# Splitting a convolution into even and odd columns in the last part of a fused transform-and-convolution kernel

**Profiler page.** The page is one execution under the profiler, slowest core; times in us unless marked ns, Lnnn a source line. Parts: engine busy times, 40 slices in busy tenths (PEclk is TensorE's granted clock), DMA queues, the critical chain, the costliest instruction groups (busy, mean ns, idle before and its releaser), DMA issues.

```text
span 1801.4 us, 24942 instructions
## 1 busy us (share of the span) xinstructions
PE 1677.2 (93%) x8296; PEld 855.2 (47%) x8296; DVE 1323.8 (73%) x1807; ACT 1300.1 (72%) x1800; POOL 1305.7 (72%) x1116
## 2 busy tenths in 40 slices
PE   2989999988997799999999999999999999999998
PEld 1334444444454455555555555555555544444443
DVE  7687778889998999777789999778689744443111
ACT  1488888887888899777778998777778962224443
POOL 1477777777778998778777888878878884336563
PEclk8899999999998899999999999999999999999999
DMA  4122222278864246677743346777633369973432
GB/s 139 38 71 101 87 94 99 87 262 287 275 221 136 96 140 228 240 250 269 259 136 123 123 150 231 263 249 258 234 102 100 109 215 352 328 241 111 126 121 78
DMA packets 225487, 316.55 MB, mean 176 GB/s; under 512 B 17776, under 2 KB 159312, under 8 KB 225360
## 3 DMA queue, kind: packets, MB, share of 16 engines
q1 hardware_dynamic: 225360, 314.96, 51.7%
HBM read 179.77 MB, written 134.74 MB: 175 GB/s over the span
## 4 chain that ended last, share of the span: by engine, by line
PE 68%; DVE 14%; ACT 9%; issue 6%; POOL 2%; DMA 0%; ACTq 0%; SPq 0%
PE psum L1011 31%; PE psum L956 12%; PE psum L967 12%; PE psum L990 11%; ACT L508 3%; ACT Z L483 2%; DVE trf L747 2%; DVE pol L770 2%; DVE bst L581 1%; PE psum L978 1%; DVE Z L741 1%; ACT pol L508 1%; ACT sq L497 1%; ACT trf L509 1%; DVE sq L759 1%
## 5 line engine op out<-in xcount | busy, mean ns | idle before, releaser
L1011 PE MATMUL psum<-conv_in,convw 128*128 128x512 f16 x2880 | 641.6, 379 | 4.5 <-POOL conv_in L366 3.1
L1011 PEld LDWEIGHTS psum<-conv_in,convw 128*128 128x128 f16 x2880 | 277.7, 97 | 361.9 <-issue 35.3
L967 PE MATMUL psum<-Grow,split 128*128 128x512 f16 x1536 | 367.4, 391 | 53.0 <-DVE Z L741 45.9
L366 POOL TENSOR_TENSOR conv_in<-x1t,conv_in 128x520 f16<-128x520 f32 x192 | 249.1, 1325 | 79.7 <-ACT conv_in L521 79.7
L990 PE MATMUL psum<-Gcol,Z 128*128 128x254 f16 (+1 forms) x2208 | 277.6, 273 | 0.9 <-issue 0.9
L528 ACT ACTIVATE Gfull<-psum,gn 128x512 f32<-128x512 f32 x128 | 99.1, 774 | 242.4 <-PE psum L1011 177.6
L386 POOL TENSOR_TENSOR sq<-sq,pol 128x512 f32<-128x512 f32 x128 | 172.1, 1344 | 140.1 <-ACT sq L504 140.0
L967 PEld LDWEIGHTS psum<-Grow,split 128*128 128x128 f16 x1536 | 151.0, 101 | 247.3 <-issue 83.9
L956 PE MATMUL psum<-arena,mixw 128*128 128x512 f32 x512 | 240.4, 597 | 16.6 <-issue 15.8
L741 DVE TENSOR_TENSOR Z<-psum,Z 128x1024 f16<-128x1024 f32 x128 | 156.1, 1219 | 124.0 <-ACT Z L483 123.9
L990 PEld LDWEIGHTS psum<-Gcol,Z 128*128 128x128 f16 x2208 | 215.3, 98 | 64.4 <-issue 30.2
(11 more groups left out here) (159 smaller groups left out, 2458.3 us busy)
## 6 DMA issues: line engine op xcount, KB each, us to landing
pol_dram<-pol SPq DMA_DIRECT2D x128, 512.0 KB, 2.9
arena<-pol_dram SPq DMA_DIRECT2D x128, 512.0 KB, 5.5
x1t<-x_dram SPq DMA_DIRECT2D x64, 640.0 KB, 4.8
raw<-x SPq DMA_DIRECT2D x64, 512.0 KB, 4.3
arena<-x SPq DMA_DIRECT2D x128, 256.0 KB, 5.3
x_dram<-arena SPq DMA_DIRECT2D x256, 128.0 KB, 2.9
out<-Gfull SPq DMA_DIRECT2D x256, 128.0 KB, 2.2
Zmid<-Z SPq DMA_DIRECT2D x184, 2.0 KB
```

The source lines that it names most:

```text
L366: ins = G.tensor_tensor(conv_in[:, k % 2, 1, rows], x1t[:, k % 2, rows], conv_in[:, k % 2, 0, rows], ALU.subtract)
L967: ins = T.matmul(psum[:, f, :], split[:, k, xt, f, c, kb, :], Grow[:, gt, kb].rearrange("p i r -> p (i r)"), start=(kb, xt, gt) == terms[0 ...
L1011: ins = T.matmul(psum[:, 5 + n, :], convw[:, b % 2, wt, (0, 2, 1)[n], kx, :], conv_in[:, k % 2, xt, blocks, 4 - kx:4 - kx + W], start=(kx, ...
```

**Old kernel.**

| what | value |
|---|---|
| time, median of 3 runs | 1801.83 us (1801.65 to 1802.28) |
| the profiled execution | 1803.16 us, span 1801.4 us |
| TensorE matmul busy | 1677.2 us, 93% |
| VectorE busy | 1323.8 us, 73% |
| ScalarE busy | 1300.1 us, 72% |
| GpSimd busy | 1305.7 us, 72% |
| DMA | mean 176 GB/s over the span |

**Computes.**

```python
x = x + L0(gn(x))    # group norm; 2-D fractional Fourier transform; |Y| and angle(Y)/pi; 1x1 mixing
x = x + L1(gn(x))    # group norm; 5x5 convolution, 32 to 32 channels, reflect padding in image space

def _L1_conv_ref(x, weight):          # x (4, 32, 256, 256), weight (32, 32, 5, 5)
    xp = jnp.pad(x, ((0, 0), (0, 0), (p, p), (p, p)), mode='reflect')
    ...
    return out[:, :, p:-p, p:-p]
```

**Change tried.** From chunk 38 on, the same trade is made along columns as well. ScalarE normalises a chunk into an "odd columns" and an "even columns" part of one of three buffers in place of the one padded tile; VectorE forms the two column differences and then the row differences (GpSimd formed them before); ScalarE and GpSimd make the high and the low part in two pieces, the inner columns and the odd ones. TensorE then makes 3 by 3 accumulators from products with 256 columns: for each of three row terms 9, 9 and 6 products, where there were 15 with 512 columns. Sums of neighbouring taps are made once for each of the last two batches. The combination of the accumulators moves from ScalarE and VectorE (two activations, two additions) to one ScalarE activation and five VectorE additions. Loading and normalising are done one chunk (two steps) earlier than before, and the weights of the last batch are placed at another point of VectorE's order. Chunks 0 to 37 are as they were.

```diff
+    FAST = 38
+    HW, FW = WP // 2, 3 * (WP // 2) - 1
+    PITCH = FW + HW
...
+        def plain(k):
+            return k if k is not None and k < FAST else None
+
+        def fast_at(n, ago):
+
+            ks = [(chunk_at(n, ago - late), late > 0) for late in (2, 0)]
+            return [k for k, late in ks if k is not None and k >= FAST and (k % NCHUNK == 0) == late]
+
+
+        raw_flat = raw[:, :, :, :, :].rearrange("p s c k w -> p (s c k w)")
+        fastx = [raw_flat[:, at:at + 6 * PITCH].rearrange("p (k n) -> p k n", k=6) for at in (2 * NB * W, 2 * NB * W + 6 * PITCH - HW)]
+        fastx.append(trf[:, :, :, :, :].rearrange("p s j i w -> p (s j i w)")[:, 0:6 * PITCH].rearrange("p (k n) -> p k n", k=6))
+        fast_odd = split[:, :, :, :, :, :, :].rearrange("p a t f c k w -> p (a t f c k w)")[:, 0:24 * (HW - 1)]\
+            .rearrange("p (s t k n) -> p s t k n", s=2, t=2, k=6)
...
-                wait(sp, "xc_lo", k - 1)
+                if k - 2 >= FAST:
+                    sp.wait_ge(S["xc_n"], k - 1)
+                else:
+                    wait(sp, "xc_lo", k - 1)
...
+            def fast_lo(k):
+                pool.wait_ge(S["xc_hi"], k + 1)
+                for i in range(3):
+                    rows = slice(2 * i, 2 * i + 2)
+                    ins = G.tensor_tensor(conv_in[:, k % 2, 1, rows], fastx[(k - FAST) % 3][:, rows, 0:WP], conv_in[:, k % 2, 0, rows], ALU.subtract)
+                ins.then_inc(S["xc_lo"], 1)
+                pool.wait_ge(S["fx_hi"], k - FAST + 1)
+                for i in range(2):
+                    rows = slice(3 * i, 3 * i + 3)
+                    ins = G.tensor_tensor(fast_odd[:, k % 2, 1, rows], fastx[(k - FAST) % 3][:, rows, WP:FW], fast_odd[:, k % 2, 0, rows], ALU.subtract)
+                ins.then_inc(S["fx_lo"], 1)
+
+            def sum_taps(b):
+                pool.wait_ge(S["ws_raw"], b - (B - 3))
+                G.tensor_tensor(tap_sums(b), convw_raw[:, :, 2:KT:2, :], convw_raw[:, :, 1:KT:2, :], ALU.add).then_inc(S["ws_sum"], 1)
...
+            def normalise_fast(k):
+                b, buf, f = k // NCHUNK, x1t[:, k % 2, 0:CB], fastx[(k - FAST) % 3][:, 0:CB]
+                bias, scale = gn2[:, b % 2, 12:13], gn2[:, b % 2, 11:12]
+                act.wait_ge(S[f"xc_in{k % 2}"], loads(k, 2))
+                act.wait_ge(S["gn2_done"], b + 1)
+                act.wait_ge(S["fold_done"], NPAIRS - WIDE // 2)
+                act.wait_ge(S["ws_ready"], 1)
+                wait(act, "ang_done", NCH if k >= FAST + 2 else 0)
+                wait(act, "fx_lo", k - FAST - 2)
+                A.activation(f[:, :, 0:W // 2], buf[:, :, 1:1 + W:2], ACT.Identity, bias=bias, scale=scale)
+                A.activation(f[:, :, FW + 1:FW + 1 + W // 2], buf[:, :, 2:2 + W:2], ACT.Identity, bias=bias, scale=scale)
+                A.activation(f[:, :, HW - 2:HW], buf[:, :, W - 1:2:4 - W], ACT.Identity, bias=bias, scale=scale)
+                A.activation(f[:, :, FW:PITCH:HW - 1], buf[:, :, 2:W - 1:W - 4], ACT.Identity, bias=bias, scale=scale)\
+                    .then_inc(S["xc_n"], 1)
+
+            def fast_hi(k):
+                act.wait_ge(S["fx_dif"], k - FAST + 1)
+                act.wait_ge(S["s1_mm"], NCH)
+                act.wait_ge(S["cv_mm"], 3 * k - 3)
+                A.copy(conv_in[:, k % 2, 0], fastx[(k - FAST) % 3][:, :, 0:WP]).then_inc(S["xc_hi"], 1)
+                A.copy(fast_odd[:, k % 2, 0], fastx[(k - FAST) % 3][:, :, WP:FW]).then_inc(S["fx_hi"], 1)
+
+            def shared_out(k):
+                b = k // NCHUNK
+                act.wait_ge(S["cv_mm"], 3 * k + 1)
+                wait(act, "cv_free", 2 * k - 2)
+                A.activation(shared[:, k % 2], psum[:, 6, :], ACT.Identity, bias=gn2[:, b % 2, 8:9], scale=gn2[:, b % 2, 9:10])\
+                    .then_inc(S["fx_mid"], 1)
...
+            def fast_columns(k):
+                f, n = fastx[(k - FAST) % 3], k - FAST + 1
+                odd_columns, even = f[:, 0:CB, 0:HW], f[:, 0:CB, FW:PITCH]
+                dve.wait_ge(S["xc_n"], k + 1)
+                V.tensor_tensor(f[:, 0:CB, HW:WP], even, odd_columns, ALU.subtract)
+                V.tensor_tensor(f[:, 0:CB, WP:FW], even[:, :, 1:HW], odd_columns[:, :, 0:HW - 1], ALU.subtract).then_inc(S["fx_col"], 1)
+                dve.wait_ge(S["fx_col"], n)
+                V.tensor_tensor(f[:, 5, 0:FW], f[:, 2, 0:FW], f[:, 3, 0:FW], ALU.subtract).then_inc(S["fx_extra"], 1)
+                V.tensor_tensor(f[:, 0, 0:FW], f[:, 0, 0:FW], f[:, 1, 0:FW], ALU.subtract)
+                dve.wait_ge(S["fx_extra"], n)
+                V.tensor_tensor(f[:, 2:5:2, 0:FW], f[:, 2:5:2, 0:FW], f[:, 1:4:2, 0:FW], ALU.subtract).then_inc(S["fx_dif"], 1)
+
+            def fast_shared(k):
+                b, n = k // NCHUNK, k - FAST + 1
+                dve.wait_ge(S["fx_mid"], n)
+                both = shared[:, k % 2].rearrange("p (c n) -> p c n", c=2)
+                V.scalar_tensor_tensor(both, psum[:, 1:2, 0:W].to_broadcast([P, 2, W]), gn2[:, b % 2, 9:10], both,
+                                       ALU.mult, ALU.add).then_inc(S["fx_both"], 1)
+
+            def fast_rows(k, h):
+                b, n = k // NCHUNK, k - FAST + 1
+                dve.wait_ge(S["cv_mm"], 3 * k + 2 + h)
+                dve.wait_ge(S["fx_both"], n)
+                dve.wait_ge(S[f"cv_out{h}"], 32 * k)
+                to = outs[:, h].rearrange("p j (i c) -> p c j i", c=2)
+                own = psum[:, 5 + 2 * h, :].rearrange("p (c j i) -> p c j i", c=2, j=2)
+                half = psum[:, 2 + h:3 + h, 0:W].rearrange("p o (j i) -> p o j i", j=2).to_broadcast([P, 2, 2, W // 2])
+                V.scalar_tensor_tensor(to, own, gn2[:, b % 2, 9:10], shared[:, k % 2].rearrange("p (c j i) -> p c j i", c=2, j=2),
+                                       ALU.mult, ALU.add).then_inc(S["fx_side"], 1)
+                dve.wait_ge(S["fx_side"], 2 * n - 1 + h)
+                V.scalar_tensor_tensor(to, half, gn2[:, b % 2, 9:10], to, ALU.mult, ALU.add).then_inc(S["cv_free"], 1)
+
+            def sum_homes(b):
+                dve.wait_ge(S["fold_done"], NPAIRS - 4 - WIDE // 2)
+                wait(dve, "ang_done", NCH if b == B - 1 else 0)
+
+            def sum_weights(b):
+                g, to = gn2[:, b % 2], conv_sums(b)
+                dve.wait_ge(S["ws_sum"], b - (B - 3))
+                V.tensor_scalar(to[:, 0], tap_sums(b), g[:, 14:15], None, ALU.mult).then_inc(S["ws_hi"], 1)
+                dve.wait_ge(S["ws_hi"], b - (B - 3))
+                V.scalar_tensor_tensor(to[:, 1], tap_sums(b), g[:, 14:15], to[:, 0], ALU.mult, ALU.subtract).then_inc(S["ws_ready"], 1)
...
+                    if chunk_at(n, -2) >= FAST:
+                        fast_rows(chunk_at(n, -2), 1)
+                    else:
+                        add_middle(chunk_at(n, -2))
+                for k in fast_at(n, 4)[:1]:
+                    fast_columns(k)
+                if stat2_at(n, 3) == B - 1:
+                    factor2(B - 1)
+                    weights(B - 1)
+                    sum_weights(B - 1)
+                for k in fast_at(n, 4)[1:]:
+                    fast_columns(k)
...
+                if (chunk_at(n, -1) or 0) >= FAST:
+                    fast_shared(chunk_at(n, -1))
+                if (chunk_at(n, -1) or 0) >= FAST:
+                    fast_rows(chunk_at(n, -1), 0)
...
+            def fast_part(k, j):
+                b, f = k // NCHUNK, k - FAST
+                if f == 0 and j == 0:
+                    pe.wait_ge(S["z_lo"], NCH)
+                    pe.wait_ge(S["y_free"], NCH)
+                parts = [(n, c) for n in (1, 0, 2) for c in (0, 2, 1)]
+                for n, c in parts[:4] if j == 0 else parts[4:]:
+                    if n == 1:
+                        pe.wait_ge(S["cv_free"], 2 * k) if f == 0 else pe.wait_ge(S["fx_mid"], f)
+                        wait(pe, "fx_both", f)
+                    else:
+                        pe.wait_ge(S["cv_part"], 2 * FAST)
+                        pe.wait_ge(S["cv_free"], 2 * k - 1 + n // 2)
+                    if c == 2:
+                        pe.wait_ge(S["ws_ready"], b - (B - 3))
+                    if c == 1:
+                        pe.wait_ge(S["fx_lo"], f + 1)
+                    x, taps = (
+                        (conv_in[:, k % 2, :, :, HW:WP], ((0, (4,)), (1, (2,)), (2, (0,)))),
+                        (fast_odd[:, k % 2], ((0, (3,)), (1, (1,)))),
+                        (conv_in[:, k % 2, :, :, 0:HW], ((0, (4, 3)), (1, (2, 1)), (2, (0,)))))[c]
+                    dst = psum[:, (2, 1, 3)[n], 0:W] if c == 2 else psum[:, 5 + n, W * c:W * c + W]
+                    blocks, r = (slice(0, 6, 5), slice(1, 4, 2), slice(2, 5, 2))[n], (0, 2, 1)[n]
+                    terms = [(sh, kx, xt, wt) for sh, kx in taps for xt, wt in ((0, 0), (1, 0), (0, 1))]
+                    for sh, kx, xt, wt in terms:
```

(59 more changed lines are left out.)

**Predicted.** TensorE was taken to set the pace, with DMA nearly full in chunks 38 to 45. Gains of 24.5 and about 4 us less about 6 lost at the handover made 22 us: 1780 us predicted, range 1764 to 1797 us.

**Outcome.** The kernel now needs 2.3% more time.

The changed kernel takes 1843.35 us (median of 4 runs, 1840.15 to 1845.21) where the kernel before takes 1801.74 us beside it: a ratio of 1.0228, 95% interval 1.0215 to 1.0241. It is slower by about 42 us. Its profiled execution has a span of 1843.4 us.

The account below looks back on a forecast made before the run.

Parts of the forecast that it names:

- A gain of 22 us: Whole kernel: 24.5 us gained in chunks 46 to 63, about 4 in chunks 38 to 45, about 6 lost at the handover.
- TensorE's price: Convolution chunks on TensorE: 256-column products at about 110 ns, so the new chunk of 72 takes about 7.9 us.
- The old chunk: Convolution alone before the change: 45 products of 512 columns at 214.6 ns each, 9.66 us on TensorE.
- VectorE's price: New chunk on VectorE: five additions 3.8 us, differences 3.4 to 4.2 us, together nearly TensorE's 7.9 us.
- The forecast's lower bound of 3.4 us for the differences: VectorE's differences in a new chunk: some 2,850 elements, at 1.47 ns each at most, put at 3.4 to 4.2 us.
- the gain of 1.36 us a chunk: Each of the 18 chunks 46 to 63: 8.3 us with waits between engines, 24.5 us gained in all.
- A gain of 4 us: Chunks 38 to 45: DMA already 0.96 busy, most of TensorE's saving becomes waiting for the mixing's loads; about 4 us gained.
- A loss of 6 us: Handover to the last batch: shorter chunks hide less norm and weight work, VectorE makes new sums; about 6 us lost.
- The gap of 6.5 us: Handover to the last batch before the change: TensorE said to pause 6.5 us between two pieces of convolution.
- My next guess: Handover: VectorE behind with chunks 45 to 47; splitting only the last batch costs 3 to 8 us there, 1799 to 1806 us.
- The strongest way to slower: VectorE, waiting for output stores, delays the mixing's additions; its chunk work exceeds 10 us: 1815 us; chance of slower 0.10.

**Why the prediction was wrong.**

**The main cause.** The split turned VectorE from an engine with much idle time into the one that sets the pace, since its new differences and GpSimd's low parts hold each other up, and at two places work that used to be out of the way came to stand ahead of work that TensorE needs. TensorE's products became as cheap as planned, but of the 29 us that this should have given in the last 16 chunks about 5 were left, and 21 us were lost at the entry (up to the first mixing product of the last batch), 7 beside the mixing and 18 at the handover (from the last mixing product to the first product of chunk 48): 42 us slower in all, 1843.35 against 1801.74 us. With GpSimd's low parts cut to four columns of each piece, and nothing else changed, the kernel took 1799.04 us, 44 us less: in its profile 22 came back in the last 16 chunks, 14 beside the mixing, 7.5 at the handover and 2.7 at the entry. That run also takes away the time of the low parts themselves, so it prices both together; but no wait of TensorE from 1400 us on in the changed kernel ended with a low part. And even without them the kernel is only about level with the one before.

A gain of 22 us was forecast. Of the 64 us between that and the measured loss about 17 lie in the last 16 chunks, 21 at the entry, 11 beside the mixing and 15 at the handover with chunks 46 and 47.

**TensorE's price was right.** A chunk of 72 products with 256 columns was put at 7.9 us, from a stretch with products of both sizes. With GpSimd's low parts taken away TensorE was the pace and a chunk took 7.93 us. The old chunk was put a little low, at 9.66 us: the 233 products counted in 50 us include some that the window's edges cut, and the read-outs of the kernel before follow one another in 9.75 us.

**VectorE's price was the first step that failed.** It was put at 7.2 to 8.0 us for a chunk, and the chunk at 8.3 us. The sum of its work by itself is in that range: 3.81 us of differences and 3.75 us of additions, 7.6 us, in the run without GpSimd's low parts. (The forecast's lower bound of 3.4 us for the differences is in none of its rows; they measured 3.81.) But in the changed kernel GpSimd works beside it, and a difference that reads both operands from SBUF (the on-chip memory that the engines work in) waits until GpSimd's instruction has ended: 645 columns took 1762 instead of 833 ns, 389 columns 1206 and 1249 instead of 602 and 569. The additions, which read one operand from PSUM (the memory of TensorE's accumulators), kept their 738 to 752 ns. So a chunk took 9.45 us, hardly less than the 9.75 us of the old one, and the gain of 1.36 us a chunk became 0.3. Adding up durations engine by engine hid this: VectorE had no such work in this stage of the kernel before, so no row of that stage could show the meeting. The Trainium skill, in "SBUF — State Buffer", section "Who interferes with whom", has the rule, with DVE for VectorE: "A DVE instruction with two SBUF inputs contends with a GpSimd instruction that reads SBUF". The trace agrees: between 1690 and 1800 us the ends of the slow differences follow the ends of GpSimd's instructions by 0.69 us (645 columns) and 0.42 us (389), which is less than what the differences take alone.

**The entry was not in the sum at all.** Loading a chunk further ahead was named as part of the change and not priced. But there were still two buffers for the loaded chunk, so the earlier load waited for GpSimd's low parts two chunks back, 31.6 us instead of 2.3, in the one in-order queue that also carries the last channels' stores, the mixing's loads and the output stores. The mixing's first load was issued 21.4 us later than before, and the mixing began 21.3 us late, at 1502.3 us. With the first two split chunks loaded, normalised and differenced at the old distance it began at 1482.7 us and the kernel took 1830.25 us, 13 us less than the changed one: that is what the early start costs net.

**The mixing went the other way.** A gain of 4 us was forecast, with DMA as the limit; the stage grew by 7.2 us. TensorE waited 15 us there for VectorE's additions, which stand behind the longer chunk work; with GpSimd's low parts away the stage took 121.1 us instead of 135.0, 6.7 less than the 127.8 of the kernel before.

**The handover was three times as dear, and its row was misread.** A loss of 6 us was forecast, and it was 18.2. The gap of 6.5 us between two pieces of convolution in the chain of waits was read as TensorE at rest. TensorE was working through it, all but 1.25 us; the chain had only moved to another engine. That the norm work would be hidden less did come, as 8.0 us of TensorE's waits for the norm sums instead of 1.25; whether through shorter chunks or through VectorE's additions ahead of the sums was not parted. The larger wait, 13.2 us, is VectorE's order: 19 us without a pause of differences, weights and sums of taps stand before the addition that frees TensorE's next accumulator. Of these the forecast had named the weights and the new sums, at 6 us with all the rest, and not the differences of two chunks. My next guess, that VectorE was behind from the split chunks just before, fell too: with only the last batch split TensorE waited 13.5 us at the same point, the handover was nearly as long (48.4 us, 31.6 before) and the kernel took 1814.80 us, still 0.74% slower. Cutting the last batch's weights to 4 of 128 columns and moving one chunk's differences behind the addition shortened it by 8.3 us.

**The strongest way to slower was half right.** It named VectorE's chunk work, at over 10 us, and its waiting for output stores in order, with 1815 us. A chunk came to 9.45 us with VectorE busy nearly all of it. The one that waited for output stores was ScalarE, 30.6 us in three pieces, because the queue was held by a load; VectorE waited 0.5 us for them between 1500 and 1640 us.

**Not settled.** About 10 of the 18 us at the handover are seen as waits and a low granted clock but were not undone by a run, and the 4.6 us by which the mixing grew when the first two split chunks were moved back were not followed further. The entry, the handover and the pace of VectorE overlap, so the parts measured by undoing do not add up to 42 us.

**What to carry to other kernels.**

Before moving elementwise work to an engine that looks idle, ask which other engine runs at the same moments and whether the two hold each other up; durations from a stage without that neighbour are a lower bound (here five differences of 3.8 us together, measured without GpSimd's low parts, took 6.3 us beside them). A load that is issued earlier helps only if its buffer is free earlier: otherwise it blocks what stands behind it in its queue (31.6 us here instead of 2.3). A gap of one engine in the chain of waits is not that engine's idle time (6.5 us here held 1.25); read its own timeline or waits first.

**What the runs showed of the hardware.**

- VectorE's tensor_tensor of two float32 operands in SBUF and GpSimd's tensor_tensor take turns by whole instructions: in the changed kernel 645 columns took 824 ns at the shortest and 1763 at the median, and GpSimd's 387 columns 874 ns at the shortest and 1224 at the median. Between 1690 and 1800 us every difference during which a GpSimd instruction ended had its own end 0.69 us (645 and 650 columns), 0.42 us (389) or 0.83 us (778) later. VectorE's scalar_tensor_tensor of 512 columns with one operand in PSUM took 738 to 752 ns in the mean, beside GpSimd's low parts and without them.
- ScalarE's activation with a scale and a bias from SBUF has a high price for few columns: 10 columns took 389 ns, 640 took 968 (medians in the changed kernel). The two ten-column edge pieces of each chunk cost it 0.8 us.
- After a wait of 13.2 us TensorE's first nine products took 2.08 us, and the granted clock from 1687.1 to 1689.2 us was 0.50, the level of 1.2 GHz; behind a wait of 1.36 us nine took 1.15 us at 1.00, the level of 2.4 GHz (1775 to 1777 us).
